# Attention and routed experts on eight cores: sine products of the rotary step turned by DMA, and one matmul for two query chunks in the weighted sum

## The chip, the cores and the metric

One Trainium2 chip, all eight cores, one launch. The time is that of the slowest core, in microseconds; several runs are given by their median.

## The reference

The input is x, two sequences of 1024 tokens with 128 features. Everything is float32.

```
xn = layernorm(x)
q  = xn @ wq.T                     # 16 heads x 64
lat = xn @ w_kv_down.T             # 64 latents a token
k, v = lat @ w_k_up.T, lat @ w_v_up.T
q, k = rope(q), rope(k)            # q * cos + rotate_half(q) * sin
a  = softmax(q k.T / 8 + causal) v ; attn = a @ wo.T
scores = sigmoid(xn @ gate.T)      # 16 experts, 4 groups; best 2 groups, then best 4 experts
ffn = sum over the chosen experts of w_e * (silu(xn @ up_e) @ down_e) + shared expert
out = x + attn + ffn
```

## The kernel before, in words

Four cores share a sequence: a core has every fourth query (256 of them, in eight chunks of 32) and makes keys for all 1024 tokens. Nothing passes between the cores. Each engine has its own instruction stream, written out by hand, with semaphores between them; each stream runs strictly in order.

The opening (up to some 26 us) loads, normalises, transposes, projects latents, expert activations and the first four heads ("quad 0").

The main loop goes over 16 steps, `STEPS`: four quads of four heads, and in each quad four pairs of query chunks (3,4), (2,5), (1,6), (0,7), in the odd quads the other way round. A chunk c sees c+1 key blocks of 128, so that each pair has nine blocks (`BLOCKS`). For pair u: TensorE gives the scores into PSUM (`scores`); VectorE adds the mask and takes the row maximum of the short chunk (`row_max(u, 0)`) and of the long one (`row_max(u, 1)`); ScalarE takes the exponential; VectorE transposes 32x32 blocks (`turn_probs`); SyncE issues four DMAs that complete the transposition (`exchange`); three steps later TensorE weighs the latents with the probabilities (`weigh`), and one step after that multiplies by the product of wv and wo (`project`); ScalarE scales by the reciprocal sums (`scale_rows`), and from pair 4 on GpSimd adds to the accumulated rows (`add_rows`), with two buffers for the scaled rows.

Each step has two slots (`fill(u, slot)`) in TensorE's, VectorE's, ScalarE's and GpSimd's streams for other work:
- Rotary work of the next quad, in five pieces z = 0 to 4, a slot each, from slots -2, 6 and 14 on for quads 1, 2 and 3 (slot number 2u + slot). Piece 0 projects the queries of four heads; pieces 1 to 4 the keys of head pair 0 (t = 0, 1) and head pair 1 (t = 0, 1). t = 0 is the projection for the cosine, t = 1 one with the halves of the head swapped, for the sine: TensorE computes each projection twice, with two arrangements of the weights. VectorE multiplies by the table, out of PSUM banks 6 and 7 (L744, L768), and GpSimd adds the two products (L927 for queries, L941 for keys). A piece's projection waits until the product before it has emptied the two banks.
- `swap_queries(n)`: SyncE copies the queries with the two heads of a pair exchanged.
- Routing, in small operations that pass between VectorE and GpSimd, at fixed slots: `route_chosen` is the fourth stage of GpSimd (turn 3 of its loop), VectorE's `route_inverse` (L853) in slot (4, 1) waits for it, `route_weights` (turn 4) waits for that and makes comb3, and TensorE transposes comb3 in slot (5, 1). In GpSimd's loop the rotary additions stand ahead of the copy of `sel` (turn 3), the routing stage and `add_rows` of the same turn.
- The expert activations are multiplied by their weights in four parts (`spread` on TensorE, `gate` on VectorE), around pair 6 and 7.
- `expert_down`: ten parts of four matmuls, two in each of the turns 10 to 14.

TensorE's turn k is: scores of pair k+1, project of pair k-4, slot 0, weigh of pair k-3, slot 1. Scores wait for the keys of their quad, so that all behind them on TensorE waits too.

## Time and profile before

| | us |
|---|---|
| median of 3 runs (lowest, highest) | 126.16 (125.79, 126.63) |
| the profiled execution | 127.39 |
| its slowest core's span (core 4) | 125.3 |
| spans of the eight cores | 120.3 to 125.3 |
| busy in core 4: PE, DVE, ACT, POOL | 108.0, 83.5, 53.9, 39.1 |

The profile shows core 4. PE is TensorE, DVE VectorE, ACT ScalarE, POOL GpSimd, SP SyncE. A float32 matmul stands as two records. Busy time of TensorE includes its pipeline, so that only the distance of starts tells what a group of matmuls costs; the chain gives such distances. The granted clock is the share of TensorE's 2.4 GHz.

### The profile page before, as it was taken

Reading aid. Unit: us, or ns where it says so; the run is one execution under the profiler, and the core shown is the slowest. Engines: PE = TensorE matmul, PEld = TensorE weight load, DVE = VectorE, ACT = ScalarE, POOL = GpSimd, SP = SyncE. Lnnn points to the kernel's source line nnn. Section 1 sums busy time; section 2 is a strip of 40 time slices with the busy share of each in tenths; the row PEclk is TensorE's granted clock in tenths of the full one; section 3 lists DMA queues with packets and bytes.
Section 4 is the critical chain, followed back from the end, with each engine's and each line's share of the span. In section 5 each row is a group of like instructions: output and inputs, shape, how many; then the busy total and the mean of one; then the engine's idle time right before and its main releaser. Section 6 shows DMA issues by size and latency. Waiting matters only on the chain.

```text
span 125.3 us, 3491 instructions; the slowest of 8 cores (120.3 to 125.3 us)
## 1 busy us (share of the span) xinstructions
PE 108.0 (86%) x1386; PEld 68.2 (54%) x1386; DVE 83.5 (67%) x197; ACT 53.9 (43%) x142; POOL 39.1 (31%) x54
## 2 busy tenths in 40 slices
PE   6939989986999919999986689999999999949991
PEld 5717745564545406645444464545757757739660
DVE  0298625735799887899998839998566477750001
ACT  3116273262143613626458151715625735841550
POOL 5000348400418251484770004184702201220220
PEclk9995999989999995999999999999899999985999
DMA  1999999990122544738436720855555645738301
GB/s 28 269 299 300 305 275 248 288 322 39 40 49 50 138 84 109 187 63 219 106 87 143 168 66 6 188 138 144 124 132 128 159 92 131 181 82 214 94 5 42
DMA packets 13888, 17.99 MB, mean 144 GB/s; under 512 B 1968, under 2 KB 10800, under 8 KB 13872
## 3 DMA queue, kind: packets, MB, share of 16 engines
q1 hardware_dynamic: 13440, 17.40, 53.4%
q10 hardware_dynamic: 432, 0.37, 1.1%
q8 instruction: 11, 0.18, 0.6%
q14 instruction: 5, 0.04, 0.1%
HBM read 7.14 MB, written 0.13 MB: 58 GB/s over the span
## 4 chain that ended last, share of the span: by engine, by line
PE 58%; DVE 20%; issue 10%; ACT 6%; DMA 4%; DVEq 0%
PE ps L430 12%; PE ps L453 10%; PE ps L329 9%; PE ps L319 8%; PE ps L463 7%; DVE prod_k L768 5%; DVE turned L794 5%; PE ps L356 4%; DMA xin<-xq 4%; PE ps L488 3%; DVE prod L744 3%; ACT scaled L549 2%; DVE prob L785 2%; ACT prob L606 2%; PE ps L303 1%
## 5 line engine op out<-in xcount | busy, mean ns | idle before, releaser
L606 ACT ACTIVATE prob<-prob,negmax 128x512 f32<-128x512 f32 (+7 forms) x32 | 24.5, 770 | 9.0 <-DVE negmax L785 9.0
L794 DVE STREAM_TRANSPOSE turned<-prob 128x1152 f32<-128x1152 f32 x16 | 22.0, 1374 | 8.6 <-ACT prob L606 8.5
L785 DVE CUSTOM_DVE_ANT_0 prob<-ps,mask 128x512 f32<-128x512 f32 (+7 forms) x32 | 23.6, 742 | 2.6 <-PE ps L430 2.5
L430 PE MATMUL ps<-kx,qx 64*32 64x384 f32 (+3 forms) x256 | 22.0, 455 | 2.9 <-DVE negmax L785 2.6
L453 PE MATMUL ps<-probT,lat 128*64 128x128 f32 x288 | 22.3, 295 | 2.0 <-ACT scaled L549 1.6
L453 PEld LDWEIGHTS ps<-probT,lat 128*64 128x64 f32 x288 | 18.8, 146 | 7.6 <-issue 7.6
L329 PE MATMUL ps<-latT,wk_sb 64*64 64x512 f32 (+1 forms) x160 | 17.6, 525 | 2.3 <-DVE prod L744 1.3
L941 POOL TENSOR_TENSOR kx<-prod_k 128x1024 f32<-128x1024 f32 x6 | 14.2, 2372 | 15.6 <-DVE prod_k L768 15.6
L430 PE MATMUL ps<-kx,qx_swap 64*32 64x256 f32 (+3 forms) x224 | 18.2, 429 | 0.0
L768 DVE TENSOR_TENSOR prod_k<-ps,rope_k 128x1024 f32<-128x1024 f32 x12 | 14.7, 1225 | 1.9 <-PE ps L329 1.9
L1005 POOL TENSOR_TENSOR acc<-acc,scaled 128x256 f32<-128x256 f32 x10 | 7.3, 731 | 24.8 <-ACT scaled L549 24.8
L549 ACT ACTIVATE scaled<-ps,rden 128x128 f32<-128x128 f32 x24 | 7.4, 364 | 17.6 <-PE ps L463 17.6
L430 PEld LDWEIGHTS ps<-kx,qx 64*32 64x32 f32 x256 | 8.0, 109 | 12.3 <-issue 10.6
L927 POOL TENSOR_TENSOR qx<-prod 128x512 f32<-128x512 f32 x4 | 5.1, 1272 | 25.7 <-DVE prod L744 25.7
L319 PE MATMUL ps<-xT,wq_sb 128*128 128x256 f32 x32 | 10.7, 493 | 1.4 <-issue 1.0
L463 PE MATMUL ps<-mix,oT 128*32 128x128 f32 (+1 forms) x256 | 11.2, 281 | 0.7 <-ACT oT L549 0.7
L319 PEld LDWEIGHTS ps<-xT,wq_sb 128*128 128x128 f32 x32 | 7.7, 253 | 4.1 <-issue 2.1
L549 ACT ACTIVATE oT<-ps 128x256 f32<-128x256 f32 (+2 forms) x20 | 6.2, 332 | 7.8 <-PE ps L453 7.8
L463 PEld LDWEIGHTS ps<-mix,oT 128*32 128x32 f32 (+1 forms) x256 | 6.1, 109 | 5.3 <-issue 3.8
L754 DVE TENSOR_TENSOR prod_k<-ps,rope_k 128x512 f32<-128x512 f32 x8 | 5.2, 686 | 5.7 <-PE ps L329 5.7
L329 PEld LDWEIGHTS ps<-latT,wk_sb 64*64 64x64 f32 x160 | 4.5, 131 | 7.3 <-DVE prod L744 2.4
L909 DVE TENSOR_TENSOR final<-xin,ps 128x256 f32<-128x256 f32 x1 | 0.4, 422 | 11.1 <-PE ps L518 11.1
(103 smaller groups left out, 122.0 us busy)
## 6 DMA issues: line engine op xcount, KB each, us to landing
probT<-turned SPq DMA_DIRECT2D x64, 144.0 KB, 2.8
rope_k<-c_rope_k SPq DMA_DIRECT2D x4, 256.0 KB, 9.3
qx_swap<-qx SPq DMA_DIRECT2D x8, 128.0 KB, 2.9
up<-e_up SPq DMA_DIRECT2D x1, 640.0 KB, 8.1
down<-e_down SPq DMA_DIRECT2D x1, 640.0 KB, 10.3
wq_sb<-wq SPq DMA_DIRECT2D x2, 256.0 KB, 7.2
wk_sb<-wk SPq DMA_DIRECT2D x2, 256.0 KB, 8.1
wv_sb<-wv SPq DMA_DIRECT2D x2, 256.0 KB, 5.8
```

Of the source, the lines that this page charges most:

```text
L319: last = nc.tensor.matmul(ps[:, PIECE_BANK + pair, t * NQ:(t + 1) * NQ], wq_sb[:, n, pair, t, :], xT[:, 0:NQ], start=True, stop=True)
L329: last = nc.tensor.matmul(ps[to:to + HD, bank + g, 0:tokens.stop - tokens.start], wk_sb[rows, 4 * n + 2 * pair + i, t, :], latT[rows, tokens],
L430: last = nc.tensor.matmul(places[CHUNK * h:CHUNK * (h + 1), at:at + width], (qx, qx_swap)[g][n % 2][row:row + HD, h // 2, c * CHUNK:(c + 1 ...
L453: last = nc.tensor.matmul(ps[half, out_bank(u), r * P:(r + 1) * P], lat[:, TOKEN_BLOCKS.index(kb), :], probT[s][:, :, place(u, r, kb), :], ...
L463: last = nc.tensor.matmul(ps[CHUNK * h:CHUNK * (h + 1), out_bank(u), (2 + r) * D:(3 + r) * D], oT[u % 2][rows, r, CHUNK * h:CHUNK * (h + 1 ...
L549: return nc.scalar.activation(dst, src, ACT.Copy, scale=scale)
L606: nc.scalar.activation(score_sb(u, r), score_sb(u, r), ACT.Exp, bias=negmax[:, col:col + 1], scale=-1.0, accum_out=den[:, col:col + 1]).th ...
L768: nc.vector.tensor_tensor(prod_k[pair][:, t].rearrange("p g (h n) -> p g h n", h=2), ps[:, PIECE_BANK:PIECE_BANK + 2, :].rearrange("p g (h ...
L785: nc.vector.tensor_tensor_reduce(score_sb(u, r), score_ps(u, r), score_mask(u, r), -HD ** -0.5, 3e38, ALU.add, ALU.min, accum_out=negmax[: ...
L794: nc.vector.transpose(turned[u % SLOTS][:].rearrange("p b i n -> p i b n"), prob[u % 2][:].rearrange("p (i b n) -> p i b n", i=BLOCKS, b=4 ...
L941: nc.gpsimd.tensor_tensor(kx[n % 2][:, pair], prod_k[pair][:, 0], prod_k[pair][:, 1], ALU.add).then_inc(keys_pool, 1)
L1005: nc.gpsimd.tensor_tensor(chunk_pair(u), chunk_pair(u), scaled[u % 2][:], ALU.add).then_inc(added, 1)
```

## The change

Two independent parts.

1. For quads 1 to 3 every projection is computed once ("native"). VectorE multiplies the same PSUM content by cosine and by sine; the sine product goes first for the keys. The sine product then has its halves swapped by SyncE: two DMAs each move every other partition of it to the neighbouring partition (`turn_queries` into `q_turned`, `turn_keys` into `k_turned`), and GpSimd adds the cosine product and what has landed. Quad 0 keeps its two projections, with the table's sign turned and subtractions in place of additions. The weights of quads 1 to 3 are half as large. The pieces start at slots -2, 6 and 16, so that those of quad 3 end in slot (10, 0) and not (9, 0); TensorE projects for pieces at offsets 0, 1 and 3. In SyncE's stream the new transfers stand behind the exchange of the same turn, and in the second turn behind `swap_queries` too. Gates 0 and 1 go to slot (6, 1), 2 and 3 to (7, 1), and every part of `expert_down` comes one slot later, the last in slot (15, 0).
2. `weigh` goes over the key blocks once: where both chunks of the pair see a block, one matmul has both as its moving operand (256 columns), out of two places of `probT`; otherwise 128 columns. `side` tells which chunk lies in which half of the output.

```diff
+def slot_of(n):
+    return (0, -2, 6, 16)[n]
+def products_at(u, slot):
+    return [(n, z) for n in range(1, QUADS) for z in range(PIECES) if slot_of(n) + (0, 1, 2, 3, 4)[z] == 2 * u + slot]
+def projections_at(u, slot):
+    return [(n, z) for n in range(1, QUADS) for z in range(3) if slot_of(n) + (0, 1, 3)[z] == 2 * u + slot]
...
+            def turn_queries(n):
+                sp.wait_ge(rope_dve, products_before(n, 1))
+                for i in range(2):
+                    sp.dma_start(q_turned[bass.ds(i, HD, step=2)],
+                                 prod[bass.ds(1 - i, HD, step=2), :, 1, :]).then_inc(in_q_turned, 16)
+            def turn_keys(n, pair):
+                sp.wait_ge(rope_dve, products_before(n, 2 * pair + 2))
+                if n >= 2:
+                    sp.wait_ge(keys_pool, keys_made(n - 1, pair))
+                for i in range(2):
+                    sp.dma_start(k_turned[pair][bass.ds(i, HD, step=2)],
+                                 prod_k[pair][bass.ds(1 - i, HD, step=2), 1]).then_inc(in_k_turned[pair], 16)
...
-            for u in range(U):
-                for n in queries_swapped_before(u):
-                    swap_queries(n)
-                exchange(u)
+            for u in range(-1, U):
+                if u >= 0:
+                    exchange(u)
+                for n in range(1, QUADS):
+                    at = 2 * u - slot_of(n)
+                    if at == 0:
+                        turn_queries(n)
+                        turn_keys(n, 0)
+                    elif at == 2:
+                        swap_queries(n)
+                        turn_keys(n, 1)
...
             def project_queries(n):
                 pe.wait_ge(in_wq[min(n, 2)], 16)
                 for pair in range(2):
-                    for t in range(2):
+                    for t in range(1 if n else 2):
...
             def project_piece(n, z):
-                pe.wait_ge(rope_dve, pieces_before(n, z))
-                if (n, z) == (QUADS - 1, 0):
-                    pe.wait_ge(gated, ECH // 2)
                 if z == 0:
+                    pe.wait_ge(rope_dve, products_before(n, 0))
+                    if n == QUADS - 1:
+                        pe.wait_ge(gated, ECH // 2)
                     project_queries(n)
                 else:
-                    project_keys(n, (z - 1) // 2, (z - 1) % 2, PIECE_BANK, slice(0, KHALF))
+                    pe.wait_ge(rope_dve, products_before(n, 2 * z - 1))
+                    project_keys(n, z - 1, 0, PIECE_BANK, slice(0, KHALF))
...
+                short, long = STEPS[u][1]
+                for kb in range(long + 1):
+                    half = slice(LAT * (kb % 2), LAT * (kb % 2) + LAT)
+                    if kb <= short:
+                        first, second = sorted(place(u, r, kb) for r in range(2))
+                        to = ps[half, out_bank(u), 0:2 * P]
+                        rows = probT[s][:, :, bass.ds(first, 2, step=second - first), :].rearrange("p h r q -> p r h q")
+                    else:
+                        to = ps[half, out_bank(u), side(u, 1) * P:(side(u, 1) + 1) * P]
+                        rows = probT[s][:, :, place(u, 1, kb), :]
+                    last = nc.tensor.matmul(to, lat[:, TOKEN_BLOCKS.index(kb), :], rows, start=(kb < 2),
+                                            stop=(kb >= long - 1), tile_position=(0, LAT * (kb % 2)))
...
-                if u == SPREAD_AT:
-                    spread(2 * slot)
-                    spread(2 * slot + 1)
-                if U - 6 <= u <= U - 2:
-                    expert_down(2 * (u - U + 6) + slot)
+                if slot == 0 and u in (SPREAD_AT, SPREAD_AT + 1):
+                    spread(2 * (u - SPREAD_AT))
+                    spread(2 * (u - SPREAD_AT) + 1)
+                if (U - 6, 1) <= (u, slot) <= (U - 1, 0):
+                    expert_down(2 * (u - U + 6) + slot - 1)
...
             def combine(n):
+                pool.wait_ge(in_q_turned, STACK * n)
                 if n >= 2:
                     pool.wait_ge(scores_done, PER_QUAD * (n - 1))
-                nc.gpsimd.tensor_tensor(qx[n % 2][:], prod[:, :, 0, :], prod[:, :, 1, :], ALU.add).then_inc(rot_done, 1)
+                nc.gpsimd.tensor_tensor(qx[n % 2][:], prod[:, :, 0, :], q_turned[:], ALU.add).then_inc(rot_done, 1)
...
             def make_keys(n, pair):
-                pool.wait_ge(rope_dve, pieces_before(n, 2 * pair + 3))
+                pool.wait_ge(rope_dve, products_before(n, 2 * pair + 3))
+                pool.wait_ge(in_k_turned[pair], STACK * n)
```

## Rows read from the trace of the kernel before

**Rows 1.** Windows of core 4, by VectorE's loop turns: busy us (instructions), clock, DMA.
```profile
46.40:50.80 4.40, 4.25 (x30) 2.72 (x31) 3.40 (x13) 1.52 (x4) 0.88 (x4) 0.61 0.51 118
...
56.30:61.90 5.60, 5.49 (x88) 2.41 (x86) 5.53 (x14) 2.65 (x8) 3.12 (x4) 1.00 0.62 156
...
65.70:71.10 5.40, 3.90 (x70) 2.59 (x66) 4.70 (x12) 2.56 (x8) 0.35 (x1) 1.00 0.64 143
71.10:78.90 7.80, 6.76 (x97) 4.04 (x98) 5.66 (x9) 2.69 (x9) 1.28 (x1) 1.00 0.28 65
...
84.30:88.50 4.20, 4.20 (x67) 2.22 (x60) 3.88 (x10) 2.22 (x8) 2.15 (x1) 0.89 0.49 123
...
92.70:97.60 4.90, 4.70 (x90) 3.49 (x90) 2.79 (x6) 2.47 (x7) 0.73 (x1) 1.00 0.56 122
```

**Rows 2.** VectorE in order of time: start, duration us; idle in brackets.
```profile
30.17 1.22 DVE L744 TENSOR_TENSOR prod<-ps,rope_q 128x1024 f32<-128x1024 f32 x1 [1.26 <-PE ps L319]
...
41.71 1.23 DVE L768 TENSOR_TENSOR prod_k<-ps,rope_k 128x1024 f32<-128x1024 f32 x1 [0.54 <-PE ps L329]
...
51.45 1.23 DVE L744 TENSOR_TENSOR prod<-ps,rope_q 128x1024 f32<-128x1024 f32 x1 [0.35 <-PE ps L319]
52.59 1.37 DVE L794 STREAM_TRANSPOSE turned<-prob 128x1152 f32<-128x1152 f32 x1
...
60.29 0.18 DVE L853 TENSOR_REDUCE route<-route 128x2 f32<-128x32 f32 x1
...
74.54 1.23 DVE L744 TENSOR_TENSOR prod<-ps,rope_q 128x1024 f32<-128x1024 f32 x1 [2.10 <-PE ps L319]
```

**Rows 3.** SyncE's issues in order of time, in stretches around two exchanges.
```profile
38.47 0.65 SPq L280 DMA_DIRECT2D probT<-turned  x1
...
55.87 0.60 SPq L280 DMA_DIRECT2D probT<-turned  x1
56.59 1.18 SPq L270 DMA_DIRECT2D qx_swap<-qx  x2
```

**Rows 4.** DMA issues: queue, count, KB each, median us from issue to landing.
```profile
probT<-turned SPq DMA_DIRECT2D x64, 144.0 KB, 2.8
...
qx_swap<-qx SPq DMA_DIRECT2D x8, 128.0 KB, 2.9
...
xin<-xk SPq DMA_DIRECT2D x1, 256.0 KB, 5.2
```

**Rows 5.** GpSimd in order of time.
```profile
52.76 1.28 POOL L927 TENSOR_TENSOR qx<-prod 128x512 f32<-128x512 f32 x1 [1.34 <-DVE prod L744]
53.98 1.04 POOL L1023 CAST sel<-sel_raw 128x1024 bf16<-128x1024 f32 x1
...
55.94 0.25 POOL L983 TENSOR_TENSOR route<-route 128x32 f32<-128x32 f32 x1
...
62.84 0.21 POOL L995 CAST comb<-route 128x32 bf16<-128x32 f32 x1
```

**Rows 6.** The chain that ended last, in order of time: start us, us, what.
```profile
14.99 0.58 PE ps L310 x4
...
27.98 2.17 PE ps L319 x8
...
31.45 1.13 PE ps L329 x8
...
91.45 1.23 PE ps L430 x24
...
94.09 1.28 PE ps L453 x18
```

**Rows 7.** The cores: span and granted clock.
```profile
core 6: 120.3 us, clock 1.000
```

**Rows 8.** Groups of instructions by form: count, busy us, mean ns.
```profile
L768 DVE TENSOR_TENSOR prod_k<-ps,rope_k 128x1024 f32<-128x1024 f32 x12 | 14.7, 1225 | 1.9 <-PE ps L329 1.9
L941 POOL TENSOR_TENSOR kx<-prod_k 128x1024 f32<-128x1024 f32 x6 | 14.2, 2372 | 15.6 <-DVE prod_k L768 15.6
```

More of the change, by code:

```diff
@@ L159, in block_kernel @@
         prod_k = [sb(f"prod_k{s}", [P, 2, 2, KHALF]) for s in range(2)]
+        q_turned = sb("q_turned", [P, 2, NQ])
+        k_turned = [sb(f"k_turned{s}", [P, 2, KHALF]) for s in range(2)]
         kx = [sb(f"kx{s}", [P, 2, 2, KHALF]) for s in range(2)]
@@ L217, in block_kernel @@
         in_q = [sem(f"in_q{s}") for s in range(2)]
+        in_q_turned = sem("in_q_turned")
+        in_k_turned = [sem(f"in_k_turned{s}") for s in range(2)]
         in_prob = [sem(f"in_prob{s}") for s in range(SLOTS)]
@@ L317, in project_queries @@
                 for pair in range(2):
-                    for t in range(2):
-                        last = nc.tensor.matmul(ps[:, PIECE_BANK + pair, t * NQ:(t + 1) * NQ], wq_sb[:, n, pair, t, :],
+                    for t in range(1 if n else 2):
+                        weights = wq_sb[:, n - 1, pair, :] if n else wq_first[:, pair, t, :]
+                        last = nc.tensor.matmul(ps[:, PIECE_BANK + pair, t * NQ:(t + 1) * NQ], weights,
                                                 xT[:, 0:NQ], start=True, stop=True)
@@ L448, in weigh @@
                     pe.wait_ge(scaled_done, 2 * u)
-                for r in range(2):
-                    c = STEPS[u][1][r]
-                    for kb in range(c + 1):
-                        half = slice(LAT * (kb % 2), LAT * (kb % 2) + LAT)
-                        last = nc.tensor.matmul(ps[half, out_bank(u), r * P:(r + 1) * P],
-                                                lat[:, TOKEN_BLOCKS.index(kb), :], probT[s][:, :, place(u, r, kb), :], start=(kb < 2), stop=(kb >= c - 1),
-                                                tile_position=(0, LAT * (kb % 2)))
+                short, long = STEPS[u][1]
[5 more added lines that the diff above has]
+                        rows = probT[s][:, :, bass.ds(first, 2, step=second - first), :].rearrange("p h r q -> p r h q")
+                    else:
+                        to = ps[half, out_bank(u), side(u, 1) * P:(side(u, 1) + 1) * P]
+                        rows = probT[s][:, :, place(u, 1, kb), :]
+                    last = nc.tensor.matmul(to, lat[:, TOKEN_BLOCKS.index(kb), :], rows, start=(kb < 2),
+                                            stop=(kb >= long - 1), tile_position=(0, LAT * (kb % 2)))
                 last.then_inc(pv_done, 1)
@@ L491, in fill @@
             def fill(u, slot):
-                for n, z in pieces_at(u, slot):
+                for n, z in projections_at(u, slot):
                     project_piece(n, z)
@@ L616, in copy_output @@
                 else:
-                    copy(to[0:LAT, 0:P], out_ps[0:LAT, 0:P])
-                    copy(to[:, P:], out_ps[:, P:]).then_inc(o_copied, 1)
+                    short, long = (slice(side(u, r) * P, (side(u, r) + 1) * P) for r in range(2))
+                    copy(to[0:LAT, short], out_ps[0:LAT, short])
+                    copy(to[:, long], out_ps[:, long]).then_inc(o_copied, 1)
             def scale_rows(u):
@@ L862, in fill @@
             def fill(u, slot):
-                if (u, slot) == (SPREAD_AT + 1, 0):
-                    gate(3)
-                for n, z in pieces_at(u, slot):
+                for n, z in products_at(u, slot):
                     turn_piece(n, z)
@@ L880, in fill @@
                     route_inverse()
-                if (u, slot) == (SPREAD_AT, 0):
-                    gate(0)
-                if (u, slot) == (SPREAD_AT, 1):
-                    gate(1)
-                    gate(2)
+                if slot == 1 and u in (SPREAD_AT, SPREAD_AT + 1):
+                    gate(2 * (u - SPREAD_AT))
+                    gate(2 * (u - SPREAD_AT) + 1)
             turn_queries(0)
```

77 lines of the change are left out of this document (43 added, 34 removed).

## The prediction

> **What bounds the kernel now.** I went first to the busy times by stretch, cut at the starts of VectorE's loop turns ("step k" is turn k of VectorE's loop, which opens with the first row maximum of chunk pair k+1). The reader is to see two regimes. In step 4 VectorE works 5.53 of 5.60 us; in the step from 92.7 us on TensorE works 4.70 of 4.90 us and VectorE 2.79 [rows 1], and so it goes on to the end. Between them lie the turns of VectorE that I call steps 6 and 7, 5.4 and 7.8 us long, where neither is full [rows 1]. Then VectorE's order of time, for what its idle time waits on: the rotary products wait 1.26, 0.54, 0.35 and 2.10 us for a projection [rows 2]. So half of the projection work taken off TensorE is worth only those gaps, until the late, TensorE-bound stage. Third, since every sine product is now to pass through a transfer, I read SyncE's issues, the landings and GpSimd's order [rows 3 to 5]. Last the chain, for TensorE's pieces [rows 6]. The clock matters too: core 4 is the slowest core, and core 6, with a granted clock of 1.000, needs 120.3 us [rows 7]; in 46.4 to 50.8 us core 4 is granted 0.61 [rows 1].
>
> **Projections halved.** Queries of a later quad: two matmuls in place of four, so 2.17 us [rows 6] becomes about 1.08. The product at 30.17 us waited 1.26 us for it [rows 2], so -1.05. Keys: one matmul group of 1.13 us [rows 6] now serves both products, and every second product needs no TensorE. The product at 41.71 us loses its 0.54 us wait [rows 2]; the one at 32.60 us still waits, as its projection still follows the queries' product. At 46.4 us the new kernel is 1.6 us ahead. The multiplication by a broadcast operand has as many elements as before, so VectorE's 1.225 us a product stay [rows 8], and GpSimd's key addition stays at 2.37 us [rows 8].
>
> **Turned products: what SyncE now carries.** Per quad six issues come in: two for the queries, two for each key pair. An issue takes about 0.6 us of SyncE (0.65, 0.60, and 1.18 for two) [rows 3], an exchange of four 2.6 us, and a landing counts from its issue: 2.8 us at 144 KB, 2.9 at 128 KB, 5.2 for 256 KB among the opening loads [rows 4]. For the new ones (128 KB each for queries, 256 KB for keys) I take 3.0 to 3.2, nearest to the transfers of the same stage, with 2.6 and 5.2 as bounds. They stand on SyncE behind the exchange of the same step, which waits for that step's transposition; GpSimd then waits for their landing, and its routing work is queued behind. Neither wait existed: before, GpSimd could add 0.1 us after the product.
>
> *Quad 1.* The second key pair's transfers follow exchange 0, first issued at 38.47 us [rows 3], now 37.4: +2.6 exchange, +1.2 swap of the queries, +0.6 first half, +3.0 landing, +2.4 addition = 47.2 us. The scores of chunk pair 4, which VectorE reads at 50.8 us, where step 3 opens, need it. With 1.2 to 2.0 us of scores (the range between full and lowered clock) and 1.0 to 1.5 of query projection the next query product starts at 49.4 to 50.7; before it was 51.45 [rows 2]. I take 50.3, so 1.15 us ahead instead of 1.95.
>
> *Quad 2, the first stall.* In the old times: the queries' product ends at 52.6, the transposition (1.37 us from 52.59) at 53.96 [rows 2]; exchange 3 is issued up to 56.5 (its last issue 55.87 + 0.60) [rows 3]; the queries' two issues start at 56.6 and 57.2 and land at 60.2. GpSimd's addition (1.28), the copy of sel (1.04) and the three operations of route_chosen (0.9 in all, the last of them 55.94 + 0.25) [rows 5] then end at 63.4. Before, they were done long before VectorE's route_inverse at 60.29 [rows 2], which waits for route_chosen. It now waits 3.1 us with the whole of VectorE behind it: 1.15 ahead becomes 1.95 behind. GpSimd goes on with the keys' addition (2.4), queued ahead of route_weights (2.1: behind route_inverse's end at 60.9, up to 62.84 + 0.21 [rows 5]); so comb3 is ready at 66.7 and TensorE, which waits for it with scores 7 queued behind, gives those at 68.2. Step 6 starts at 68.2 and not 65.7: 2.5 behind.
>
> **Steps 6 to 9, another order.** A step costs VectorE 1.6 (row maxima), 1.3 (transposition), 0.1, and 1.15 for each product, 0.6 for each gate, by the distances of its starts. Step 6 now has two gates: 4.2, against 5.4 with three [rows 1]. Step 7 has two gates and no product (before: one gate, two products), with some 0.2 us of waiting for an exponential: 4.4 against 7.8 [rows 1], its 2.10 us wait gone [rows 2]. Step 8 has products 0 and 1: 5.2 against the 5.4 from 78.9 to 84.3 [rows 1]. The covers are TensorE's: its load there is scores 1.23, weighing 1.28 [rows 6] and projections of 1.1, under each step. So step 9 starts at 84.3 + 2.5 - 1.2 - 3.4 - 0.2 = 82.0 us, 2.3 ahead.
>
> **Quad 3, the second stall.** The products of quad 3 end one step later, in step 10; the scores of chunk pair 12 need them, and the key transfers go behind exchange 9. From step 9's start: row maximum 0.4, product 1.15, transposition 1.3, exchange 2.6, swap 1.2 (its own addition is ready by then), +0.6, landing 3.2, addition 2.4 = 12.9 us: 94.9. In the kernel before those scores start at 91.45 [rows 6]. So +3.5 us, and everything behind them on TensorE is as much later. From there on TensorE sets the end, as before.
>
> **The weighted sum.** Columns stay; of 9 matmuls in a step, 1 to 4 go. After that point there are 8 weighings with 20 merges, each taking out two of the profile's records. 18 records take 1.28 us (71 ns each) at 128 columns; the four at 256 columns of the latents take 0.58 us (145 each, start and drain included) [rows 6]. By the second a merge saves nothing, by pure cost per record 71 ns each: 0 to 2.8 us. I reckon 0.1 us of the 0.58 for start and drain (an estimate: what a short run of records shows beyond a long one), so 120 ns, and take 20 ns for each of 40 records: -0.8 us. What is weighed against it: The Trainium skill (TensorE: Matmul & The Clock Gate, "Back-to-back issue gap") has a sustained 81 ns at 128 and 131 ns at 512 columns; an estimate between them for 256 is 98 ns, a merge would save 64 ns a record and the sum would be 1.8 us lower. The trace's 71 ns is nearer to cost by column.
>
> **The down-projection parts and the clock.** One part (0.7 us) moves from before the turning point to the last step, ahead of weigh 12, where the scaled rows are awaited: 0 net (0.7 if that cover is gone). TensorE now idles 3 to 4 us before 94.9, and behind an idle stretch the clock was 0.61 over 4.4 us [rows 1], which cost some 1.7 us of work; before, the 0.89 from 84.3 to 88.5 [rows 1] cost 0.5. I take +0.5, between -0.5 and +1.7.
>
> **Sum.** +3.5 - 0.8 + 0.5 = +3.2 us on the profiled execution's 127.39 us (its span 125.3, the first and last waits around it 2.1). That execution lies 1.0% above the median of the three runs, 126.16 us; the difference applied to that gives **129.4 us**. Its own range, with landings of 2.8 to 3.6 us and the bounds of weighing and clock, is 127.4 to 131.5.
>
> **Rivals.** (a) *The transfers are hidden*: the two stalls don't show, as three steps lie between product and use for most data. Then what counts is -1.95 of removed waits, -1.2 - 3.4 - 0.2 in steps 6 to 8, +1.0 in step 9, and -0.8: 119.6 us. For it speaks that quads 1 and 2 leave about 8 us for their keys; against it that the stalls are in queues, not in bandwidth: 3.1 us for GpSimd's routing, and the last keys have one step. The Trainium skill says in "Rules for kernel authors" of DMA: Bandwidth & Descriptors to issue early and wait late so that the fixed cost overlaps; that is this rival. Chance 0.08. (b) *Only the last keys are late*: the routing is in time (a landing of queries is not what GpSimd waits for, or routing has slack that I miss). Step 9 starts at 77.6, the scores of pair 12 at 90.5 (-0.95), then -0.8 and 0.5: 124.9 us. Chance 0.14. (c) *Half-tile transfers over every other partition are dear*: at 5.2 us to land, as the 256 KB load [rows 4], each of the two stalls grows by 2.1 us, and the first of them is handed on in full to the second, as both lie in order on VectorE: 133.5 us; it decides from a landing of about 4 us on. Chance 0.13. (d) *The change doesn't pay where it should*: merged reads of two blocks run no faster, or slower by their fourth dimension; weighing costs 0 to +0.8: 130.4, inside the forecast's range.
>
> **Chances.** Forecast with (d) 0.65, (a) 0.08, (b) 0.14, (c) 0.13. Eight in ten lie between 124.8 and 132.3. A difference under 1% can't be told from none. Faster by over 1% (under 124.9): (a), half of (b): 0.16. Within 1%: the rest of (b) and the forecast's lower end: 0.14. Slower: 0.70.
>
> **What would show it.** Right: VectorE idle about 3 us ahead of route_inverse, waiting for GpSimd; SyncE issuing q_turned after exchange 3; TensorE idle 3 us or more ahead of the last quad's first scores with GpSimd's kx as releaser; products that wait for projections nowhere but at the start. Wrong: route_inverse without a wait, landings over 4 us, or weighing steps at under 1.0 us.

## The result: 10.7% slower

The changed kernel takes 139.92 us (median of 4, 139.76 to 140.23), the kernel before 126.38 us in the same job (median of 4, 125.79 to 126.63): ratio 1.107, 95% interval 1.103 to 1.112. Forecast were 129.4 us, between 124.8 and 132.3. The sign was right, the size wrong by a factor of four: +13.5 us in place of +3.2. In some executions the cores of one die show a lower granted clock than the others and take longer: the medians of this document are over all executions of a kernel, the ratios and intervals over those without it (of best_again, all of whose twelve were such, over all).

The profile after is of core 1, span 138.1 us, in an execution of 140.23 us; the one before was of core 4, 125.3 us in 127.39. The difference of the spans is 12.8 us. From the page, busy time and the span in 40 slices:

```profile
PE 104.8 (76%) x1246; PEld 64.2 (46%) x1246; DVE 87.5 (63%) x197; ACT 53.9 (39%) x142; POOL 38.8 (28%) x54
...
PE   6929989869399269877019999974709999987991
...
DVE  0399274568974979992796689999520348684001
...
PEclk9986999999856986999855799999755799999999
```

A slice is 3.45 us. The PE row has holes in slices 11, 14, 20 to 21 and 30; the clock row is low in 12 and 13, in 16, in 21 to 23 and in 29 to 32. The same steps as in [rows 1] (steps 2, 4, 6, 7, 9 and 11 of VectorE's loop). The columns are the stretch, its length, the busy us of PE, PEld, DVE, ACT and POOL with the number of instructions, the granted clock, the DMA share and GB/s:

```profile
49.56:53.99 4.43, 4.28 (x32) 2.37 (x34) 3.43 (x14) 1.52 (x4) 0.88 (x4) 0.62 0.26 60
59.05:70.07 11.02, 5.43 (x82) 2.98 (x82) 7.46 (x14) 2.63 (x7) 5.99 (x9) 0.89 0.83 236
74.63:80.46 5.83, 5.83 (x87) 3.87 (x82) 3.99 (x9) 2.85 (x9) 0.00 (x0) 0.72 0.49 114
80.46:85.06 4.60, 4.02 (x70) 2.63 (x69) 3.98 (x11) 2.99 (x10) 0.00 (x0) 1.00 0.57 130
90.08:95.14 5.06, 4.09 (x60) 1.99 (x60) 5.05 (x10) 2.13 (x7) 0.52 (x1) 1.00 0.80 242
106.28:110.80 4.52, 4.52 (x48) 3.08 (x56) 1.99 (x4) 2.52 (x7) 0.73 (x1) 0.74 0.00 0
```

Step 4, once 5.60 us with VectorE full [rows 1], lasts 11.02. Taken as start after less start before, the delay is to be laid beside the forecast of it. The two cores can be compared so, as they open the loop alike, with the first row maximum at 28.21 us before and 28.12 after:

| place | before | after | delay | forecast |
|---|---|---|---|---|
| step 2 opens | 46.40 | 49.56 | +3.2 | -1.6 |
| route_inverse | 60.29 | 66.54 | +6.25 | +1.95 |
| step 6 opens | 65.70 | 74.63 | +8.9 | +2.5 |
| step 9 opens | 84.30 | 90.08 | +5.8 | -2.3 |
| scores of pair 12 | 91.45 | 103.86 | +12.4 | +3.5 |
| end of the span | 125.3 | 138.1 | +12.8 | +3.2 |

**The two stalls that were forecast.** GpSimd and VectorE of core 1 in order of time (start, duration, idle before and its releaser):

```profile
33.22 1.29 POOL L985 TENSOR_TENSOR qx<-prod,q_turned 128x512 f32<-128x512 f32 x1 [8.36 <-DMA q_turned<-prod]
...
46.20 2.34 POOL L1000 TENSOR_TENSOR kx<-prod_k,k_turned 128x1024 f32<-128x1024 f32 x1 [5.12 <-DMA k_turned<-prod_k]
...
63.39 1.26 POOL L985 TENSOR_TENSOR qx<-prod,q_turned 128x512 f32<-128x512 f32 x1 [8.81 <-DMA q_turned<-prod]
64.59 1.04 POOL L1082 CAST sel<-sel_raw 128x1024 bf16<-128x1024 f32 x1
...
66.25 0.25 POOL L1042 TENSOR_TENSOR route<-route 128x32 f32<-128x32 f32 x1
66.46 2.34 POOL L1000 TENSOR_TENSOR kx<-prod_k,k_turned 128x1024 f32<-128x1024 f32 x1
...
101.42 2.34 POOL L1000 TENSOR_TENSOR kx<-prod_k,k_turned 128x1024 f32<-128x1024 f32 x1 [1.85 <-issue]
```
```profile
33.20 0.17 DVE L874 TENSOR_TENSOR route<-route 128x8 f32<-128x8 f32 x1
33.41 1.12 DVE L875 TENSOR_TENSOR route<-route 128x8 f32<-128x8 f32 x1
...
38.99 1.22 DVE L825 TENSOR_TENSOR prod_k<-ps,rope_k 128x1024 f32<-128x1024 f32 x1 [0.82 <-PE ps L378]
...
43.35 0.42 DVE L842 CUSTOM_DVE_ANT_0 prob<-ps,mask 128x256 f32<-128x256 f32 x1 [1.98 <-PE ps L480]
...
46.30 2.26 DVE L888 TENSOR_SCALAR route<-route 128x8 f32<-128x8 f32 x1
...
66.54 0.19 DVE L910 TENSOR_REDUCE route<-route 128x2 f32<-128x32 f32 x1 [3.50 <-POOL route L1042]
66.76 2.07 DVE L911 TENSOR_SCALAR route<-route 128x2 f32<-128x2 f32 x1
...
77.17 1.38 DVE L851 STREAM_TRANSPOSE turned<-prob 128x1152 f32<-128x1152 f32 x1 [1.84 <-ACT prob L661]
...
106.28 0.29 DVE L842 CUSTOM_DVE_ANT_0 prob<-ps,mask 128x128 f32<-128x128 f32 x1 [5.34 <-PE ps L480]
```

Route_inverse waits 3.50 us for route_chosen (1.84 to 4.11 over the eight cores; forecast 3.1). GpSimd gets there late, since its addition at 63.39 waited 8.81 us for q_turned. SyncE around it and around the last quad:

```profile
59.59 1.30 SPq L297 DMA_DIRECT2D q_turned<-prod  x2
...
92.68 1.17 SPq L307 DMA_DIRECT2D k_turned<-prod_k  x2
93.94 2.50 SPq L317 DMA_DIRECT2D probT<-turned  x4
96.55 1.17 SPq L289 DMA_DIRECT2D qx_swap<-qx  x2
97.81 1.15 SPq L307 DMA_DIRECT2D k_turned<-prod_k  x2
```

The last keys are issued at 97.81, added by 103.76 (101.42 + 2.34), and TensorE starts the scores of pair 12 at 103.86, 13.8 us after step 9 opened (forecast 12.9). The 0.9 us more is an issue queue again: exchange 9 could have started when its transposition ended at 92.9, but the key transfers of the step held SyncE until 93.9. The landings were as reckoned in the median, while single ones of k_turned took up to 4.6 us:

```profile
probT<-turned SPq DMA_DIRECT2D x64, 144.0 KB, 2.8
k_turned<-prod_k SPq DMA_DIRECT2D x12, 256.0 KB, 2.9
...
q_turned<-prod SPq DMA_DIRECT2D x6, 128.0 KB, 2.6
```

**What was not forecast, first: VectorE and GpSimd collide.** Set the two fences of time side by side. L874 starts at 33.20, 0.02 us before GpSimd's addition, and takes 0.17 us on eight elements a partition. Its neighbour L875, of the same shape, starts 0.2 us into the addition and takes 1.12: it ends at 34.53, the addition at 34.51. L888 (46.30 + 2.26 = 48.56) ends with the addition of 46.20 (48.54), and L911 (68.83) with that of 66.46 (68.80). Every core shows the first of these (on L874 or L875), five of eight the second, seven the third. Products and row maxima, which read PSUM, run beside additions at their usual length, and so do transpositions. The page has these stretches as VectorE *busy*, 87.5 us against 83.5: no wait is listed.

The traces of all kernels of this document, eight cores each, show the same without an exception. A TENSOR_TENSOR or TENSOR_SCALAR of the routing (SBUF to SBUF, 2 to 32 elements a partition) began in the midst of one of these additions 157 times, and each time it ended within 0.06 us of the addition's end. A TENSOR_REDUCE or RECIPROCAL as small did so 469 times and always kept its usual 0.14 to 0.19 us; L910 above is one.

The Trainium skill (SBUF — State Buffer, "SBUF: two separate sides") says that VectorE and GpSimd share one port pair as an exclusive lock: the instruction that starts first holds it to its end, and the other blocks. On VectorE's side it concerns instructions in a two-port mode, and those with two SBUF inputs while GpSimd's reads SBUF. The trace agrees: the later instruction ends 0.02 to 0.03 us after the first.

The kernel before has one such collision, L831 with 1.08 us at 44.32, beside an addition that ends at 45.37. It is there on all eight cores (1.07 to 1.08 us). The additions now start when a landing allows, and fell on three of the small operations.

**Second: the clock.** TensorE of core 1 in windows, columns as in [rows 1]:

```profile
32.00:36.00 4.00, 2.76 (x44) 1.70 (x43) 3.90 (x13) 1.29 (x2) 1.29 (x1) 1.00 0.43 165
36.00:38.00 2.00, 1.06 (x8) 0.30 (x8) 2.00 (x2) 1.31 (x5) 1.03 (x1) 0.74 0.00 0
38.00:42.00 4.00, 4.00 (x32) 2.42 (x32) 2.55 (x7) 1.04 (x2) 1.82 (x3) 0.50 0.48 112
...
63.00:72.00 9.00, 2.02 (x32) 1.39 (x32) 5.43 (x11) 2.52 (x7) 7.07 (x14) 0.76 0.64 177
72.00:78.00 6.00, 6.00 (x68) 3.49 (x67) 3.50 (x7) 2.74 (x8) 2.20 (x1) 0.51 0.43 98
...
101.00:106.00 5.00, 2.14 (x24) 0.75 (x24) 0.00 (x0) 0.00 (x0) 3.02 (x2) 0.50 0.52 122
```
```profile
36.94 1.98 PE L378 MATMUL ps<-latT,wk_sb 64*64 64x512 f32 x8 [2.19 <-DVE prod_k L825]
...
71.81 0.39 PE L561 MATMUL ps<-identb,comb 128*128 128x128 bf16 x2 [6.14 <-DVE prod_k L825]
```

The clock falls to 0.50 (1.2 GHz) after TensorE has idled 2.19 us ahead of the projection at 36.94, which then takes 1.98 us; the one at 31.45 before took 1.13 [rows 6]. It is 0.51 from 72 to 78 us, behind the 6.14 us of idle time ahead of the transposes of comb3, and 0.50 again behind the idle time ahead of pair 12. The forecast had a cost of the clock in one place, 0.5 us, before pair 12. The first idle stretch has two halves: TensorE, with half its projections gone, runs ahead and waits for the product's bank, and that product is late by the collision at 33.41. Idle stretches of this length did not always bring the fall. In eight kernels (the changed one, native_alone, wait_q, route_first, turn_first, both_first, quad3_early and all_three) TensorE idles 2.17 to 2.35 us at this place on all 64 cores: the projection behind it took 1.21 to 1.99 us on 48 of them, and 1.09, its length at full clock, on 16, core 5 of the changed kernel among them. In the other eight with the new order of steps, seven without the collision and reproject, the longest idle stretch there is 1.32 us, and every such projection took 1.09.

### The profile page after: what moved, and what is told of

Read it like the earlier page. It is cut to its first block, busy times and chain, and to the rows that moved or that the text cites. A ratio compares the mean times of both kernels' runs of the same rounds, so it can differ in the third digit from the quotient of the medians.

```text
span 138.1 us, 3229 instructions; the slowest of 8 cores (132.0 to 138.1 us)
## 1 busy us (share of the span) xinstructions
PE 104.8 (76%) x1246; PEld 64.2 (46%) x1246; DVE 87.5 (63%) x197; ACT 53.9 (39%) x142; POOL 38.8 (28%) x54
## 4 chain that ended last, share of the span: by engine, by line
PE 43%; DVE 19%; issue 13%; DMA 8%; SPq 6%; ACT 6%; POOL 2%; DVEq 0%; POOLq 0%
PE ps L480 10%; PE ps L509 8%; PE ps L518 6%; PE ps L378 5%; DVE prod_k L825 4%; DVE prob L842 4%; PE ps L406 4%; SPq L317 4%; DMA xin<-xq 4%; PE ps L364 3%; DVE turned L851 3%; ACT prob L661 3%; DMA qx_swap<-qx 2%; PE ps L543 2%; DMA q_turned<-prod 2%
## 5 line engine op out<-in xcount | busy, mean ns | idle before, releaser
L480 PE MATMUL ps<-kx,qx 64*32 64x384 f32 (+3 forms) x256 | 24.3, 496 | 8.2 <-DVE negmax L842 3.9
L851 DVE STREAM_TRANSPOSE turned<-prob 128x1152 f32<-128x1152 f32 x16 | 22.0, 1374 | 11.9 <-ACT prob L661 11.8
L509 PE MATMUL ps<-probT,lat 128*64 128x128 f32 (+1 forms) x208 | 21.7, 335 | 6.4 <-ACT scaled L604 4.4
L509 PEld LDWEIGHTS ps<-probT,lat 128*64 128x64 f32 x208 | 15.6, 145 | 12.9 <-issue 10.4
L1000 POOL TENSOR_TENSOR kx<-prod_k,k_turned 128x1024 f32<-128x1024 f32 x6 | 14.1, 2348 | 10.1 <-DMA k_turned<-prod_k 5.1
L985 POOL TENSOR_TENSOR qx<-prod,q_turned 128x512 f32<-128x512 f32 x3 | 3.8, 1272 | 37.6 <-DMA q_turned<-prod 37.6
L378 PE MATMUL ps<-latT,wk_sb 64*64 64x512 f32 x48 | 7.4, 693 | 4.4 <-DVE prod_k L825 2.4
L543 PE MATMUL ps<-down,hid 128*128 128x128 f32 x40 | 8.1, 333 | 0.0
L480 PEld LDWEIGHTS ps<-kx,qx_swap 64*32 64x32 f32 x224 | 6.7, 114 | 1.8 <-issue 1.4
L543 PEld LDWEIGHTS ps<-down,hid 128*128 128x128 f32 x40 | 6.0, 216 | 2.2 <-issue 2.2
L434 PE MATMUL ps<-prob 128*128 128x256 f32 x14 | 5.8, 598 | 1.2 <-DVE prob L754 1.2
```

Of the source, the lines that this page charges most:

```text
L378: last = nc.tensor.matmul(ps[to:to + HD, bank + g, 0:tokens.stop - tokens.start], weights, latT[rows, tokens], start=True, stop=True, tile ...
L480: last = nc.tensor.matmul(places[CHUNK * h:CHUNK * (h + 1), at:at + width], (qx, qx_swap)[g][n % 2][row:row + HD, h // 2, c * CHUNK:(c + 1 ...
L509: last = nc.tensor.matmul(to, lat[:, TOKEN_BLOCKS.index(kb), :], rows, start=(kb < 2), stop=(kb >= long - 1), tile_position=(0, LAT * (kb ...
L543: nc.tensor.matmul(ps[:, 6 + i, 0:D], hid[:, c, i * P:(i + 1) * P], down[:, c, :], start=(c == 0), stop=False)
L851: nc.vector.transpose(turned[u % SLOTS][:].rearrange("p b i n -> p i b n"), prob[u % 2][:].rearrange("p (i b n) -> p i b n", i=BLOCKS, b=4 ...
L1000: nc.gpsimd.tensor_tensor(kx[n % 2][:, pair], prod_k[pair][:, 0], k_turned[pair][:], ALU.add).then_inc(keys_pool, 1)
```

## The experiments

All medians in us; each ratio is against the kernel before in the same job. Its medians were 126.81 (weigh_alone, native_alone, no_turn, reproject), 126.48 (unwaited, both_first, quad3_early, all_three), 126.73 (route_first, turn_first, all_four, best) and 126.61 (wait_q, wait_k, late_q, best_again).

| kernel | us | ratio | interval |
|---|---|---|---|
| weigh_alone | 127.60 | 1.0045 | 1.0008 to 1.0083 |
| native_alone | 141.40 | 1.117 | 1.106 to 1.127 |
| no_turn | 123.74 | 0.975 | 0.968 to 0.982 |
| reproject | 144.61 | 1.139 | 1.130 to 1.148 |
| unwaited | 123.98 | 0.988 | 0.980 to 0.997 |
| wait_q | 136.86 | 1.082 | 1.074 to 1.090 |
| wait_k | 136.78 | 1.078 | 1.069 to 1.087 |
| route_first | 136.64 | 1.078 | 1.070 to 1.086 |
| turn_first | 138.34 | 1.095 | 1.089 to 1.100 |
| both_first | 133.76 | 1.069 | 1.059 to 1.080 |
| quad3_early | 138.51 | 1.095 | 1.080 to 1.109 |
| all_three | 129.28 | 1.029 | 1.024 to 1.033 |
| late_q | 138.84 | 1.094 | 1.087 to 1.101 |
| all_four | 129.29 | 1.020 | 1.012 to 1.029 |
| best | 125.98 | none | 123.52 to 126.93 us |
| best_again | 126.80 | 0.997 | 0.992 to 1.003 |

### One part at a time

**weigh_alone**: the kernel before with the new weighing loop alone.
```
-                for r in range(2):
-                    for kb in range(c + 1):
...
+                for kb in range(long + 1):
+                    if kb <= short:
+                        rows = probT[s][:, :, bass.ds(first, 2, step=second - first), :].rearrange("p h r q -> p r h q")
```


> The kernel before with the merged weighted sum alone. The prediction's estimate for the later 8 of 16 weighings is -0.8 us, and the earlier ones lie beside VectorE's work, so 125.6 us; if each of the records costs alike (71 ns), -2.8 us or 123.6; if cost goes by columns alone, 126.4 and no difference.

Slower by 0.45%, interval above 1. The weighing of the pair that took 1.28 us in 18 records [rows 6], from its chain:

```profile
94.95 1.27 PE ps L464 x10
```

Eight fewer records and 0.01 us: the time goes by columns. The -0.8 us of the forecast did not come, as its rival (d) had it.

**native_alone**: the changed kernel with the old weighing loop.


> The changed kernel with the weighted sum as before (9 matmuls a step). If the transfers and what waits for them make the whole loss, it is as slow as the changed kernel or 0.8 us slower: 140 to 141 us. If the merged weighted sum is part of the loss (two far blocks read by one matmul), it is faster than the changed kernel, 137 or less.

141.40 us, as the theory of the transfers expected: the whole loss is in the projections' part.

**no_turn**: no turning transfers; GpSimd adds the sine product as it stands, so the exchange of its halves is left out.
```
-                        turn_queries(n)
-                        turn_keys(n, 0)
...
-                pool.wait_ge(in_q_turned, STACK * n)
+                pool.wait_ge(rope_dve, products_before(n, 1))
```


> The changed kernel without the turning transfers: GpSimd adds the sine product as it stands (left out: the exchange of its halves), so SyncE issues none of the 18 transfers and GpSimd waits for none. Theory of the queues: the loss goes with them, 119.6 to 122 us, as the rival with hidden transfers had it. Theory of the clock (half of the projections gone, so TensorE falls to its lower level between 38 and 60 us whatever SyncE does): still 126 us or more, with granted clocks of about 0.91. Theory of VectorE's slow small instructions (three of the routing took 1.1, 2.3 and 2.1 us in place of 0.2, 1.1 and 0.2, 4 us in all): if the transfers slow them, they are fast here; if the arrangement of code does, they stay and the time is some 124.

The loss goes with the transfers, but 123.7 us is more than the 119.6 to 122 expected. Of the three long small operations one is left, of 1.07 us, as in the kernel before. So the halved projections and the new order of the steps are worth about 3.1 us, half of the 6.5 of rival (a). The clock row of its page beside that of after:

```profile
PEclk9998699999999995589999999999999999999999
```

**reproject**: the changed kernel, with every projection computed for both products again and the old waits between TensorE and VectorE.
```
-                for t in range(1 if n else 2):
+                for t in range(2):
```


> The changed kernel with each projection computed twice again (same weights, the second result equals the first), with the waits between TensorE and VectorE as before; transfers unchanged. Theory of the clock: TensorE's clock returns to some 0.97 and the time falls to 134 to 136 us in spite of more work. Theory of the queues: nothing is gained and the waits for projections come back, 140 to 142 us.

Neither theory expected so much. With the work back, TensorE's idle stretch ahead of the projection near 37 us is 1.16 to 1.32 us, and the projection takes 1.09 us on all eight cores, so the first fall of the clock is gone; yet the time went up by another 3 points. Thinner work of TensorE is thus not the main cost. How much the clock costs this run can't say, as it also adds work and waits for projections.

### Traffic or waits

**unwaited**: every transfer is issued, as in the changed kernel; GpSimd neither waits for it nor reads it. VectorE waits for a landing before it writes the product's tile again.
```
-                pool.wait_ge(in_k_turned[pair], STACK * n)
+                    dve.wait_ge(in_k_turned[pair], STACK * (n - 1))
```


> The changed kernel with all 18 turning transfers issued as before, but GpSimd adds the unturned product and waits for no landing (left out: the use of what was turned; VectorE waits for the last quad's transfers before it writes a product buffer again). It parts SyncE's occupancy and the traffic from GpSimd's waits. Theory of GpSimd's waits: near the kernel without transfers, 124 to 126 us. Theory of traffic (transfers slow VectorE's small instructions, TensorE idles longer and its clock falls): the slow instructions stay and the time is 129 to 133 us.

All 18 issues and all the bytes, and 124.0 us. Against no_turn, issues on SyncE and traffic by themselves cost little: 0.2 us by the medians of the two jobs, 1.3 points by the ratios, whose intervals meet. The long small operations are not made by traffic: in this kernel one remains, 1.07 us, as before. What costs 15.9 us (139.92 - 123.98, of two jobs; 11.9 points by the ratios) is that GpSimd waits for the landings.

**wait_q, wait_k**: unwaited, with only the queries' landing, or only the keys', waited for and read.


> As unwaited (124.0 us), but GpSimd waits for the queries' transfers and adds what they turned (left out: the use of the turned keys). By the prediction's first stall, some 3 us before route_inverse and 0.6 to 2.5 behind it, plus the collision of GpSimd's first addition with route_pairs and the clock behind it: 130 to 133 us.

> As unwaited (124.0 us), but GpSimd waits for the keys' transfers and adds what they turned (left out: the use of the turned queries). Second stall (last keys, 5 us of idle time before pair 12, less what was idle anyway) and the collision of a key addition with route_ranks: 130 to 133 us. If this and wait_q add up to 16 us over unwaited, the two are independent; if their sum is less, one makes the other worse.

Each alone costs 12.8 to 12.9 us over unwaited, both together 15.9; each kernel ran longer than the 130 to 133 us expected of it. The waits of VectorE, of core 7 of wait_q:

```profile
42.43 0.42 DVE L845 CUSTOM_DVE_ANT_0 prob<-ps,mask 128x256 f32<-128x256 f32 x1 [2.00 <-PE ps L480]
66.16 0.19 DVE L913 TENSOR_REDUCE route<-route 128x2 f32<-128x32 f32 x1 [5.21 <-POOL route L1044]
...
102.23 0.29 DVE L845 CUSTOM_DVE_ANT_0 prob<-ps,mask 128x128 f32<-128x128 f32 x1 [2.38 <-PE ps L480]
```

and of core 1 of wait_k, with GpSimd and TensorE ahead of the one at 71.06:

```profile
48.31 0.26 DVE L896 MAX8 top<-route 128x8 f32<-128x16 f32 x2 [1.41 <-POOL route L1023]
71.06 0.69 DVE L844 CUSTOM_DVE_ANT_0 prob<-ps,mask 128x512 f32<-128x512 f32 x1 [4.78 <-PE ps L480]
...
102.12 0.29 DVE L844 CUSTOM_DVE_ANT_0 prob<-ps,mask 128x128 f32<-128x128 f32 x1 [7.03 <-PE ps L480]
```
```profile
63.76 2.35 POOL L1002 TENSOR_TENSOR kx<-prod_k,k_turned 128x1024 f32<-128x1024 f32 x1 [7.04 <-issue]
66.07 0.24 POOL L1049 TENSOR_TENSOR route<-route 128x32 f32<-128x32 f32 x1
...
67.96 0.21 POOL L1056 CAST comb<-route 128x32 bf16<-128x32 f32 x1
...
68.27 0.37 PE L561 MATMUL ps<-identb,comb 128*128 128x128 bf16 x2 [4.81 <-issue]
```

Both landings stall routing, at different stages. In wait_q route_chosen stands behind the addition of the queries, and route_inverse waits for it. In wait_k route_chosen is in time (route_inverse runs at 60.75), but route_weights (66.07 to 68.17) stands behind the addition of quad 2's first keys, whose transfer landed at 63.64; TensorE, which transposes its comb3 at 68.27, gives the scores of pair 7 late, and VectorE reads them at 71.06. The keys' landing also stalls the last quad's scores. Whichever is late, VectorE stands some 5 us between 60 and 72 us, and the other comes for little. The costs of the two don't add.

The collisions are not needed for a loss of this size: in wait_k the cores 0 to 3, 5 and 6 have no small operation over half a microsecond, and TensorE idles only 1.23 us near 37 us on every core. It idles 5.5 to 6.2 us later on, ahead of the scores of pair 4, and gives them at half its clock (a first record of 1.03 us, 0.59 at full), and over the span the cores are granted 0.898 to 0.934, where no_turn has 0.955 to 0.996.

### Order in the queues

**route_first**: in GpSimd's turn, routing stands ahead of the rotary additions (the loop over `products_at(k, 0) + products_at(k, 1)` goes behind `stage()`). **turn_first**: in SyncE's turn, the queries' transfers go ahead of the exchange and the second keys' ahead of the swap. **both_first** has both.
```
+                for n in range(1, QUADS):
+                    if 2 * u == slot_of(n):
+                        turn_queries(n)
                 if u >= 0:
                     exchange(u)
...
+                        turn_keys(n, 1)
                         swap_queries(n)
-                        turn_keys(n, 1)
```


> The changed kernel with only GpSimd's order turned round (routing stage ahead of the rotary additions). Both orders together gave 133.8 us against 139.9. If GpSimd's place in line is the first stall and its additions no longer start just before VectorE's tensor_scalar of route_ranks and route_inverse (in the changed kernel those end when GpSimd's addition ends), nearly all of it comes from here: 134 to 135.5 us, with those two operations at 0.2 us. If SyncE's place is what counts, 138 or more.

> The changed kernel with only SyncE's order turned round. The queries' transfers leave 2.5 us earlier, so the stall before route_inverse shrinks from about 3 to 0.5 us, and the last keys come 1.2 us earlier; the collisions with GpSimd's additions stay or move: 135 to 137 us.

> The changed kernel with two orders turned round: SyncE issues the queries' turning transfers ahead of the exchange of that turn, and the second key pair's ahead of the swap; GpSimd does its routing stage ahead of the rotary additions. Theory of the first stall (route_inverse waits for GpSimd, which waits for q_turned): that wait of 3 us and the late comb3 behind it vanish, about -8 us with the wait for the exponential: 132 us. If the stall is only a symptom of earlier delays, 137 or more. The second stall, before the scores of pair 12, stays but shrinks by 1.2 us.

GpSimd's order alone returns 2.9 points of the 10.7, SyncE's 1.2, both 3.8, each less than expected (136.64, 138.34 and 133.76 us). In route_first the collision on L888 is gone, that on L911 is down to 0.50 to 0.62 us on four cores, and the first one is on all eight as it was.

**quad3_early**: the last quad's projections back in their old slots, with the gates and down-projection parts as before.
```
-                return (0, -2, 6, 16)[n]
+                return (0, -2, 6, 14)[n]
```


> The changed kernel with the third quad's pieces back in slots 14 to 18, and the gates and down-projection parts where they were. Theory of the second stall (keys of quad 3 one step late: 5.3 to 5.8 us of VectorE's idle time before pair 12): it vanishes, at the price of one more wait in step 7: 135 to 137 us. Otherwise 139 to 141.

**all_three**: both_first and quad3_early.


> Both orders turned round and the third quad's pieces early. If queue positions are the loss: 126 to 129 us, and all waits of GpSimd for landings are hidden. If the traffic itself costs (slow small instructions, clock), over 130.

In both_first VectorE waits directly ahead of route_inverse on no core, but on the core of its page it then waits 6.90 us, where the changed kernel waited 5.34, ahead of the scores of pair 12. In quad3_early that wait shrinks to 1.89, but the stall of quad 2 stays (2.28 ahead of route_inverse), and only 1.2 points of the ratio come back. On top of both_first, the same edit brings 4.0 points. Stalls that lie one behind the other cover each other, so that an edit's worth depends on the one ahead of it.

### The collisions

**late_q**: the changed kernel; GpSimd's first addition of the loop waits until VectorE's route_pairs is through, as nothing needs that addition so soon. **all_four**: the same edit with all_three.
```
                 pool.wait_ge(in_q_turned, STACK * n)
+                if n == 1:
+                    pool.wait_ge(dve_own, pairs_done[0])
```


> The changed kernel, with GpSimd's first addition of turned queries made to wait until VectorE's route_pairs is over; all else is as changed. VectorE's 1.12 to 1.28 us operation there goes back to 0.17. If that 1 us tips TensorE's clock, the waits of 0.82 and 1.98 us at 38 to 43 us vanish too: -2 to -3.5 us, 136.5 to 138 us. Otherwise 139.

> The kernel all_three (129.3 us), and GpSimd's first addition of turned queries waits until VectorE's route_pairs is over. Theory of the collision (a small VectorE operation with two SBUF inputs that starts while GpSimd adds ends only with it: 1.28 us for 0.17, which lengthens TensorE's idle time from 1.2 to 2.3 us and lets its clock fall at 38 us, 2.8 us of waits behind it): all three vanish, -2 to -4 us: 125.5 to 127.5 us. If the clock falls for other reasons, -1 us: 128.3.

In late_q the operation of 1.1 us is gone on all eight cores, and with it TensorE's slow projection and VectorE's waits of 0.82 and 1.98 us; that on route_inverse's second operation stays, 2.07 us on every core. Step 2 opens 5.4 us earlier than in the changed kernel (15.56 against 20.93 us, counted from each core's own first row maximum, median of eight cores), but the time falls by only 1.1 us (138.84 against the 139.92 of another job). VectorE now waits in other places of the same stretch (core 6),

```profile
50.02 0.26 DVE L897 MAX8 top<-route 128x8 f32<-128x16 f32 x2 [1.56 <-POOL route L1026]
54.23 1.23 DVE L803 TENSOR_TENSOR prod<-ps,rope_q 128x1024 f32<-128x1024 f32 x1 [1.62 <-PE ps L366]
```

since the addition at 47.45 there still waits 6.02 us for k_turned and routing stands behind it. all_four has no small operation over a microsecond left on six of its cores (1.11 and 1.29 us on cores 0 and 3), and is at 1.020 where all_three was at 1.029; the intervals overlap, and the 125.5 to 127.5 us expected were not reached.

**best**: all_four with all of a turn's turning transfers ahead of its exchange. **best_again** is the same kernel in five rounds.


> As all_four, and SyncE issues every turning transfer ahead of the exchange of its turn. The last keys come 2.5 us earlier, so the 2 us wait before pair 12 goes: 124 to 126 us, 1 us or more under the kernel before. If the exchange, now behind, becomes late for the weighing three steps on, no gain over all_four.

> The kernel best again, in five rounds: 124.5 to 126 us, 0.5 to 1.5% faster than before, as its first runs (125.98 against 126.73, no verdict) had it.

126.80 us, ratio 0.997 with 1 inside the interval: as fast as the kernel before, and no faster; the gain expected of it did not come. No version that computes the reference beat the kernel before. Its page has VectorE 82.5 us busy and a low clock early in the loop, as the kernel before has [rows 1]. The 3 us down to no_turn were not recovered, and over half of them go with a lower clock. From the opening of step 11 to the end no_turn takes 30.9 us (median of the eight cores) and best_again 32.5 to 32.6 on seven cores, whose clock falls once more near 110 us (core 1: 0.82 from 108 to 112 us, 0.75 from 112 to 116); its core 0, at 1.00 from 100 to 116 us, takes 30.8.

## Why the prediction was right or wrong

**Held.** The sign and both stalls, each with its place and its queue: route_inverse behind route_chosen behind q_turned behind exchange 3 (3.50 us measured, 3.1 forecast), and the last keys behind exchange 9 and the swap (13.8 from step 9 on, 12.9 forecast). Landings were 2.6 to 2.9 us in the median, so rival (c) fell. What rival (a) counted on is seen in unwaited, where the same issues with no early wait cost little; in the changed kernel GpSimd waits for them with others' work behind it in its queue. No product waits over a microsecond for a projection after 38 us.

**Failed: the offset at which quad 1 leaves.** The prediction's step "at 46.4 us the new kernel is 1.6 us ahead" is the first that failed: it was 3.2 us behind. It counted what was taken away and looked at no side effect; no_turn, with no more collisions than the kernel before, is there 1.5 us ahead. Up to there core 1 loses 0.95 us to L875 and 0.82 + 1.98 to TensorE at 1.2 GHz behind its idle time, and 2.09 to L888 where the kernel before lost 0.9 to L831, together 4.9 us, and 4.8 were missed. That late_q opens this step 5.4 us earlier shows the first collision as the cause. But it is not half of the whole miss of 9.6 us, large as it is: at the end late_q is only 1.1 us faster.

**Failed: from there to step 6.** The forecast lets the kernel go from 1.6 us ahead to 2.5 behind, a loss of 4.1. The changed kernel loses 5.2, and late_q, without the first collision, 8.9. At step 6 late_q is 6.5 us behind where 2.5 was forecast: by that alone it would miss 132.3 us, the upper end of the range, which lies 2.9 us above the forecast. Each column counts from the core's own first row maximum, median of eight cores:

| opens at | before | changed | late_q | wait_k |
|---|---|---|---|---|
| step 2 | 17.96 | 20.93 | 15.56 | 15.56 |
| query product of quad 2 | 22.80 | 25.54 | 23.60 | 23.47 |
| route_inverse | 31.63 | 37.12 | 35.44 | 32.25 |
| step 6 | 37.08 | 45.21 | 43.53 | 41.74 |

In late_q the head start is gone at quad 2's query product, 0.8 us behind where 1.15 ahead was forecast: TensorE idles 4.75 to 6.02 us for the keys of quad 1 and gives the scores of pair 4 at half its clock. The sum had that only as the upper end of "1.2 to 2.0 us of scores". Between route_inverse and step 6 both kernels lose 2.6 us, of which the forecast has 0.55. L911 takes 2.07 us beside GpSimd's key addition, which follows route_chosen at once in its queue, and so meets it on seven cores of eight. And what TensorE waited for last ahead of scores 7 was not comb3, as the prediction has it (that was ready at 71.2), but the last key product of quad 2 (1.22 us from 70.53), which VectorE could only do behind route_inverse and L911: its end at 71.75 released TensorE at 71.81.

**Failed: step 6.** 4.2 us forecast, 5.83 measured, although its two gates are as reckoned. The prediction had TensorE's scores, weighing and projections lie under VectorE's work there. They covered nothing after a 6.14 us hole at a clock of 0.51: the weighing at 76.42 took 2.01 us (1.28 in [rows 6]), scores came late, and VectorE waited 1.84 us for an exponential. Steps 7 and 8 took 4.60 and 5.02 (forecast 4.4 and 5.2).

**Mis-sized: clock and weighing.** +0.5 was set for one low stretch. The scores of pair 12 at 0.50 took 2.4 us and not 1.23. From the opening of step 11 on, the end comes 31.8 us later, against 32.6 in core 4 of the kernel before. That is no gain: core 4 (and core 0) had a clock of 0.72 from 110 to 116 us there, the other six cores took 30.8 to 31.0, and the median of the changed kernel's cores is 31.5. So behind the last stall 0.5 us was lost. The -0.8 for merging was nothing.

**Rivals.** GpSimd's waits for landings, which the forecast names, are the origin of the loss: unwaited, which issues the same transfers, is 15.9 us faster. None of the rivals had the collisions, or a clock that falls at each new hole. How the 9.6 us divide was not measured: the first collision with what follows it, 3.75 us on core 1's own rows, is worth 1.1 us as long as the key landing of the same quad stays late (late_q), and wait_k loses 12.8 us with hardly a collision. What the low clock costs by itself no run shows, as none changed the clock alone. That the forecast had the sign right is owed to its two stalls, and not to its sum, whose terms for quad 1 and for step 6 were wrong.

## What to carry to other kernels

A transfer put between two engines cost here its place in the queues far more than its bytes: ask what stands behind the waiting instruction on its engine, and put short work with a due time ahead of it (route_first alone returned 2.9 points of the 10.7). When an engine's start times move, look at what its long instructions will overlap on a neighbour; a collision shows as a long *busy* time of a small operation, so compare the durations of one line's instructions, not only waits. And before trusting a gain from removed work on an engine that then idles, count what its clock does behind the idle time, and mend stalls in order of time, as what one is worth depends on those ahead of it.

## What the runs showed of the hardware

- A VectorE TENSOR_TENSOR or TENSOR_SCALAR from SBUF to SBUF that starts in the midst of a GpSimd addition of two SBUF tiles ends with it, however small it is: 157 of 157 within 0.06 us, up to 2.35 us in place of 0.17. TENSOR_REDUCE and RECIPROCAL (469 of 469), transpositions and operations out of PSUM keep their length.
- A merged matmul of 256 columns costs as much as two of 128 in this tiling: 10 records in 1.27 us, 18 in 1.28.
- The projection near 37 us ran at full clock behind up to 1.32 us of idle time in every case; behind 2.17 to 2.35 us it was slowed on 48 cores of 64. Behind 2.97 to 2.98 us ahead of the scores of pair 4 (no_turn) the first record took 0.59 us on three cores and 1.01 to 1.03 on five: the same idle time is followed by either level.
- SyncE's transfers between SBUF tiles, 0.6 us an issue, landed in the median in 2.6 us (128 KB), 2.8 (144 KB) and 2.9 (256 KB, single ones up to 4.6), though the new ones go by halves over every other partition.
